# Row transposes of one chunk moved from TensorE to DMA, with all instruction lists in a new order, in an attention and quantised feed-forward kernel

## What was changed

`PE_ROWS` goes from six chunks to seven, so the four middle row tiles of chunk 6 take the way of chunks 0 to 5 (`hid_whole` on ScalarE, `hid_transpose` by DMA), and only chunk 7 keeps `hid_transposes` and `hid_copy`. One GpSimd wait is rewritten to match. The job lists of all five engines are put in another order, in the start-up, the repeated step and the finish. No other job is added or taken away. The core of the diff, with the end of the lists:

```diff
-        PE_ROWS = (NCH - 2) * TT
+        PE_ROWS = (NCH - 1) * TT
...
 # SyncE, finish
+                hid_transpose(6, 0)
                 y_transpose(7, 1, 0)
+                hid_transpose(6, 1)
                 y_transpose(7, 1, 1)
+                store(5, 0)
+                store(5, 3)
+                hid_transpose(6, 2)
+                hid_transpose(6, 3)
...
 # TensorE, finish
                 x1k_job(NCH - 1, 1, 0)
-                down(NCH - 3, 3)
-                hid_transposes(NCH - 2, 0)
                 x1k_job(NCH - 1, 1, 1)
                 gate_up(NCH - 1, 1, 0)
-                hid_transposes(NCH - 2, 1)
+                gate_up(NCH - 1, 1, 1)
                 down(NCH - 2, 0)
-                gate_up(NCH - 1, 1, 1)
                 gate_up(NCH - 1, 1, 2)
+                gate_up(NCH - 1, 1, 3)
                 down(NCH - 2, 1)
-                hid_transposes(NCH - 2, 2)
-                gate_up(NCH - 1, 1, 3)
                 down(NCH - 2, 2)
-                hid_transposes(NCH - 2, 3)
                 keep_busy(8)
+                hid_transposes(NCH - 1, 0)
                 down(NCH - 2, 3)
-                hid_transposes(NCH - 1, 0)
+                hid_transposes(NCH - 1, 1)
+                hid_transposes(NCH - 1, 2)
+                down(NCH - 1, 0)
+                down(NCH - 1, 1)
+                hid_transposes(NCH - 1, 3)
+                down(NCH - 1, 2)
+                down(NCH - 1, 3)
                 keep_busy(5)
...
 # ScalarE, finish
-                hid_copy(NCH - 2, 0)
...
+                hid_whole(NCH - 2, 0)
...
+                hid_whole(NCH - 2, 1)
...
                 hid_quantise(NCH - 2, 2)
+                hid_quantise(NCH - 2, 3)
                 silu(NCH - 1, 1, 0)
-                hid_copy(NCH - 2, 1)
-                hid_quantise(NCH - 2, 3)
+                hid_whole(NCH - 2, 2)
                 silu(NCH - 1, 1, 1)
-                hid_copy(NCH - 2, 2)
+                hid_whole(NCH - 2, 3)
                 silu(NCH - 1, 1, 2)
-                hid_copy(NCH - 2, 3)
...
 # GpSimd
-                pool.wait_ge(hT_ps, m * TT + j - 1 - PE_ROWS)
+                pool.wait_ge(s_hw, m * TT + j - 1)
...
 # VectorE, finish
+                hid_max(NCH - 2, 0, 1)
                 y_max(NCH - 1, 0)
...
                 down_scale(NCH - 3, 3)
-                hid_max(NCH - 2, 0, 1)
                 y_whole(NCH - 1, 1)
...
                 last_factor(NCH - 1, 2)
                 last_hidden(NCH - 1, 3)
+                down_scale(NCH - 2, 3)
                 last_max(NCH - 1, 1, 3)
```

More of the change, by code:

```diff
@@ L422, in start_up @@
+                y_transpose(3, 1, 0)
+                hid_transpose(2, 0)
+                store(1, 1)
+                hid_transpose(2, 1)
+                y_transpose(3, 1, 1)
+                store(1, 2)
                 store(1, 0)
[L423 to L426, removed]
+                hid_transpose(2, 2)
+                hid_transpose(2, 3)
+                load_x(7, 1)
+                store(1, 3)
@@ L868, in start_up @@
                 qkv_job(2, 0, "q1")
+                out_job(1, 0)
                 gate_up(0, 0, 1)
-                out_job(1, 0)
+                out_job(1, 1)
                 gate_up(0, 0, 2)
-                out_job(1, 1)
+                qkv_job(2, 0, "v1")
+                xa_job(1, 1)
+                x_transposes(3, 1, 0)
+                x_transposes(3, 1, 1)
                 gate_up(0, 0, 3)
[L874 to L877, removed]
                 y_job(1, 1, 0)
@@ L880, in start_up @@
                 y_job(1, 1, 1)
+                gate_up(1, 1, 0)
                 qkv_job(3, 1, "k0")
+                x1k_job(1, 1, 0)
                 qkv_job(3, 1, "q0")
-                x1k_job(1, 1, 0)
-                gate_up(1, 1, 0)
                 x1k_job(1, 1, 1)
-                down(0, 0)
[L887 to L893, removed]
+                gate_up(1, 1, 1)
+                qkv_job(3, 1, "v0")
+                out_job(2, 0)
+                gate_up(1, 1, 2)
+                out_job(2, 1)
+                qkv_job(3, 1, "k1")
+                gate_up(1, 1, 3)
+                xa_job(2, 0)
+                down(0, 0)
                 y_job(2, 0, 0)
                 down(0, 1)
-                qkv_job(3, 1, "k1")
+                qkv_job(3, 1, "q1")
                 down(0, 2)
-                qkv_job(3, 1, "q1")
                 y_job(2, 0, 1)
+                qkv_job(3, 1, "v1")
                 down(0, 3)
-                qkv_job(3, 1, "v1")
             def step(n, b):
@@ L918, in step @@
                 out_job(c[1], 0)
+                gate_up(c[2], p[2], 3)
                 out_job(c[1], 1)
-                gate_up(c[2], p[2], 3)
                 qkv_job(c[0], p[0], "v0")
+                qkv_job(c[0], p[0], "k1")
                 xa_job(c[1], p[1])
-                qkv_job(c[0], p[0], "k1")
+                down(c[3], 2)
                 y_job(c[1], p[1], 0)
-                down(c[3], 2)
                 qkv_job(c[0], p[0], "q1")
@@ L948, in finish @@
                 qkv_job(NCH - 2, 0, "q1")
-                out_job(NCH - 3, 1)
                 gate_up(NCH - 4, 0, 3)
                 qkv_job(NCH - 2, 0, "v1")
+                xa_job(NCH - 3, 1)
                 x_transposes(NCH - 1, 1, 0)
-                xa_job(NCH - 3, 1)
                 x_transposes(NCH - 1, 1, 1)
+                down(NCH - 5, 2)
                 y_job(NCH - 3, 1, 0)
-                down(NCH - 5, 2)
                 z_job(NCH - 1, 1)
                 down(NCH - 5, 3)
-                y_job(NCH - 3, 1, 1)
@@ L960, in finish @@
                 qkv_job(NCH - 1, 1, "k0")
                 qkv_job(NCH - 1, 1, "q0")
-                x1k_job(NCH - 3, 1, 0)
+                y_job(NCH - 3, 1, 1)
                 gate_up(NCH - 3, 1, 0)
                 qkv_job(NCH - 1, 1, "v0")
+                gate_up(NCH - 3, 1, 1)
+                x1k_job(NCH - 3, 1, 0)
+                qkv_job(NCH - 1, 1, "k1")
+                down(NCH - 4, 0)
                 x1k_job(NCH - 3, 1, 1)
-                gate_up(NCH - 3, 1, 1)
-                down(NCH - 4, 0)
+                gate_up(NCH - 3, 1, 2)
@@ L978, in finish @@
                 qkv_job(NCH - 1, 1, "v1")
-                down(NCH - 4, 3)
                 y_job(NCH - 2, 0, 1)
                 gate_up(NCH - 2, 0, 0)
+                down(NCH - 4, 3)
+                gate_up(NCH - 2, 0, 1)
                 x1k_job(NCH - 2, 0, 0)
+                x1k_job(NCH - 2, 0, 1)
                 down(NCH - 3, 0)
-                gate_up(NCH - 2, 0, 1)
-                x1k_job(NCH - 2, 0, 1)
+                gate_up(NCH - 2, 0, 2)
+                out_job(NCH - 1, 0)
@@ L1257, in start_up @@
                 x1k_copy(1, 1, 0)
+                hid_whole(0, 0)
+                exp_of(3, 1, "q0")
+                hid_quantise(0, 1)
                 x1k_copy(1, 1, 1)
-                phi_k(3, 0)
-                exp_of(3, 1, "q0")
                 nc.scalar.preload_act_table_set("silu_and_others")
                 silu(1, 1, 0)
+                silu(1, 1, 1)
+                hid_factor(0, 1)
+                hid_quantise(0, 2)
+                hid_whole(0, 1)
                 x1_high(2, 0)
-                hid_factor(0, 1)
-                hid_whole(0, 1)
                 x1_high(2, 1)
-                hid_quantise(0, 2)
+                phi_k(3, 0)
+                hid_quantise(0, 3)
                 hid_whole(0, 2)
-                silu(1, 1, 1)
-                hid_quantise(0, 3)
+                silu(1, 1, 2)
                 hid_whole(0, 3)
-                silu(1, 1, 2)
                 silu(1, 1, 3)
                 nc.scalar.preload_act_table_set("natural_log_exp_and_others")
-                first_inverse(3, 0)
-                hid_factor(1, 0)
                 exp_of(3, 1, "k1")
                 y_quantise(2, 0, 0)
+                hid_factor(1, 0)
+                first_inverse(3, 0)
                 hid_quantise(1, 0)
@@ L1342, in finish @@
                 silu(NCH - 4, 0, 0)
+                hid_whole(NCH - 5, 2)
+                x1_high(NCH - 3, 0)
                 silu(NCH - 4, 0, 1)
-                x1_high(NCH - 3, 0)
+                x1_high(NCH - 3, 1)
+                hid_whole(NCH - 5, 3)
                 nc.scalar.preload_act_table_set("natural_log_exp_and_others")
@@ L1391, in finish @@
+                hid_whole(NCH - 4, 2)
+                phi_k(NCH - 1, 1)
+                hid_whole(NCH - 4, 3)
                 silu(NCH - 3, 1, 3)
+                nc.scalar.preload_act_table_set("natural_log_exp_and_others")
+                exp_of(NCH - 1, 1, "q1")
+                hid_factor(NCH - 3, 0)
+                first_inverse(NCH - 1, 0)
+                y_quantise(NCH - 2, 0, 0)
+                hid_quantise(NCH - 3, 0)
+                hid_quantise(NCH - 3, 1)
+                first_inverse(NCH - 1, 1)
@@ L1539, in start_up @@
                 weight_quantise(6)
-                weight_whole(0)
+                weight_quantise(7)
```

(197 more changed lines are left out.)

424 lines of the change are left out of this document (189 added, 235 removed).

## The computation

```python
# x is 128 sequences of 32 tokens, 256 wide: 4,096 rows
h = x @ W_base.T + lora1(x)                 # adapter chosen per sequence
q, k, v = split(h @ W_qkv.T)                # linear attention, phi = elu + 1
attn = q * cumsum(k * v) / (q * cumsum(k) + eps)
x1 = x + attn @ W_out.T * HD ** (-0.5)
y = x1 @ W.T + lora2(x1)
# feed-forward: weights and activations rounded to 8-bit levels, one scale per row
gate, up = split(quant(y) @ quant(w_gate_up).T)       # 2 x 704 columns
hid = silu(gate) * up
out = x1 + quant(hid) @ quant(w_down).T
```

## Where the time went without the edit

| | |
|---|---|
| time, median of 3 runs | 306.67 us (305.2 to 306.9) |
| time of the profiled execution | 306.25 us |
| span of the profiled execution | 304.5 us |
| TensorE busy | 282.3 us (93%) |
| VectorE busy | 259.9 us (85%) |
| ScalarE busy | 241.1 us (79%) |
| GpSimd busy | 196.3 us (64%) |
| mean granted TensorE clock | 0.999 of full speed |

### Profiler output for the unedited kernel

The page is one execution under the profiler, slowest core; times in us unless marked ns, Lnnn a source line. Parts: engine busy times, 40 slices in busy tenths (PEclk is TensorE's granted clock), DMA queues, the critical chain, the costliest instruction groups (busy, mean ns, idle before and its releaser), DMA issues. The chain is left out here.

```text
span 304.5 us, 4851 instructions
## 1 busy us (share of the span) xinstructions
PE 282.3 (93%) x1529; PEld 212.0 (70%) x1529; DVE 259.9 (85%) x406; ACT 241.1 (79%) x391; POOL 196.3 (64%) x185
## 2 busy tenths in 40 slices
PE   8989889899999999998999899799899999799984
PEld 4867668687677767766876678578677677478552
DVE  3497789798899979996999699967989998977996
ACT  1635774575879889999999998789889999976972
POOL 1008539957494497568748863945893997687391
PEclk9999999999999999999999999999999999999999
DMA  7955000163301134511126020631101521322222
GB/s 224 350 126 173 1 0 2 36 199 96 71 0 32 31 53 112 72 34 43 45 60 165 2 52 1 121 77 38 26 2 36 139 46 43 69 62 65 66 70 87
DMA packets 48866, 22.27 MB, mean 73 GB/s; under 512 B 36221, under 2 KB 48458, under 8 KB 48842
## 3 DMA queue, kind: packets, MB, share of 16 engines
q1 hardware_dynamic: 48762, 21.91, 29.2%
q10 hardware_dynamic: 80, 0.07, 0.1%
HBM read 9.84 MB, written 4.20 MB: 46 GB/s over the span
## 5 line engine op out<-in xcount | busy, mean ns | idle before, releaser
L1504 POOL TENSOR_TENSOR shared<-shared 128x704 f32<-128x704 f32 x31 | 53.0, 1723 | 20.3 <-ACT shared L1148 20.2
L1952 DVE TENSOR_TENSOR shared<-sw_b,ps_gu 128x1408 f32<-128x1408 f32 x30 | 48.4, 1612 | 4.2 <-PE ps_gu L488 2.8
L488 PE MATMUL ps_front<-xT_hi,Wc_hi 128*128 128x512 f32 x96 | 42.5, 442 | 0.8 <-DVE kphi L1861 0.8
L488 PE MATMUL ps_gu<-W1T,shared 128*128 128x512 bf16 x180 | 40.6, 362 | 2.5 <-DMA shared<-yw 1.3
L488 PE MATMUL ps_front<-xT_hi,Wc_lo 128*128 128x512 f32 x96 | 37.9, 395 | 0.0
L488 PE MATMUL ps_front<-xT_lo,Wc_hi 128*128 128x512 f32 x96 | 37.9, 394 | 0.0
L1493 POOL TENSOR_TENSOR attn<-rcp,num 128x512 f32<-128x512 f32 x16 | 23.1, 1446 | 22.9 <-DVE rcp L1894 22.7
L1486 POOL TENSOR_TENSOR num<-qphi,kvsum 128x512 f32<-128x512 f32 x16 | 24.2, 1515 | 13.7 <-DVE kvsum L1883 11.8
L1148 ACT ACTIVATE shared<-shared,ymax 128x704 f32<-128x704 f32 x32 | 28.0, 879 | 6.1 <-DVE shared L1952 5.5
L488 PE MATMUL ps_front<-attn,WoT 128*128 128x256 f32 x128 | 30.8, 383 | 1.9 <-DVE x1f L1901 1.6
L488 PEld LDWEIGHTS ps_gu<-W1T,shared 128*128 128x128 bf16 x180 | 16.2, 97 | 23.0 <-issue 4.8
(11 more groups left out here) (201 smaller groups left out, 761.1 us busy)
## 6 DMA issues: line engine op xcount, KB each, us to landing
x_in<-in_x_dram SPq DMA_DIRECT2D x8, 512.0 KB, 5.4
out_dram<-shared SPq DMA_DIRECT2D x32, 128.0 KB, 1.9
shared<-in_L_ffn_w_gate_up_dram SPq DMA_DIRECT2D x1, 1408.0 KB, 9.1
shared<-in_L_attn_W_qkv_dram SPq DMA_DIRECT2D x3, 256.0 KB, 4.9
shared<-in_L_ffn_w_down_dram SPq DMA_DIRECT2D x1, 704.0 KB, 10.1
sw_b<-scale_dram SPq DMA_DIRECT2D x1, 704.0 KB, 3.9
shared<-hw SPq DMA_TRANSPOSE x24, 2.8
shared<-in_L_cond_Wt_dram SPq DMA_DIRECT2D x1, 256.0 KB, 3.5
```

The costliest lines, as they stand in the source:

```text
L488: return nc.tensor.matmul(o, lhsT, rhs, start=start, stop=stop)
L1504: nc.gpsimd.tensor_tensor(gu[:, j, F:F2], gu[:, j, F:F2], gu[:, j, 0:F], ALU.mult).then_inc(s_hid, 1)
L1952: V.tensor_tensor(gu[:, j, :], sw_b[:], gu_bank(m, j)[:, 0:F2], ALU.mult).then_inc(s_gu, 1)
```

## Forecast, written ahead of the run

TensorE was taken to bound the kernel until the last chunk, then VectorE and the last chunk's feed-forward latency. Gains of 1.0 us (transposes) and 0.9 us (hidden maximum), reordering at zero, summed to -1.9 us: 304.8 us, range 300.0 to 309.0 us.

## Measured

Slower: a run takes 1.7% more time than it did.

The changed kernel took 312.22 us (median of 4 runs, 309.06 to 315.13) beside 306.24 us for the kernel before. The ratio is 1.0173 with a 95% interval of 1.0126 to 1.0220, so it is slower by 1.3 to 2.2%. The profiled execution (315.13 us, span 313.3 us) is the longest of the four, with TensorE at its lower clock level in three short stretches; the ratio leaves it out.

What follows compares the result with a forecast made beforehand.

Steps and rivals of the forecast that it cites:

- the reordering: Repeated steps: new job order worth 1 to 2% either way, as TensorE has only 0.8 us idle there; put at zero.
- Two microseconds less on TensorE: Chunk 6: 24 of 36 transposes into ps_hT leave TensorE, 2.0 us; 1.0 us counted, before the last chunk's gate-up.
- The four tiles as mere filler in the last 20 us: Chunk 6's four tiles, last 20 us: only filler, though VectorE takes them in list order.
- the estimate of about 2 us later per tile: Chunk 6's down products: each about 2 us later after quantising, waiting 2.8 us for DMA instead of about half a microsecond.
- No gain on ScalarE: ScalarE, chunk 6: four copies of 0.892 us become four roundings of 0.866 us, gaining nothing.
- The hidden maximum: VectorE, ahead of the last y rounding: new order moves 0.98 us out of the chain; 0.9 us counted.
- The way to the other side: DMA queue at the end: y transpose waits 2.8 us behind a hidden transpose, about 309 us; slower overall had chance 0.30.

## Review

### Why the prediction was wrong

**The main cause.** The kernel became 1.73% slower because the new order of the lists makes TensorE wait. Either half of the new order did so without the DMA transposes; both halves together without them were not run. With the new order of start-up and repeated step alone, and chunk 6 still on TensorE, the kernel took 309.86 us beside 305.25 us. With the new order of the finish alone and chunk 6 still on TensorE it took 315.55 us beside 305.93 us, and with chunk 6 by DMA 312.42 us beside 305.25 us. The prediction had said that the reordering can be worth 1 to 2% either way and that any new wait on TensorE lengthens the run, and then put it at zero in the sum; this is the step that failed. TensorE's idle time over the whole trace was 22.2 us before. In the changed kernel's trace it was 29.7 us, 7.5 of the 8.8 us by which the span grew. With the new finish alone and chunk 6 on TensorE, at the full clock throughout, it was 28.5 us, 6.3 of 6.7 us.

**What the waits are.** TensorE takes its list in order, and before the change more independent work stood between a job and its consumer. The gate-ups of chunk 6 show two kinds in the changed kernel. The second waits 1.48 us for VectorE to empty the PSUM tile that both use, where no wait was: the x1k transposes and a down product had stood between them, and only a down product is left there. (Those x1k transposes had waited 1.09 us for ScalarE.) The first waits 1.55 us for its y transpose where it waited 0.78 us, because VectorE's rounding ahead of the transpose took 1.46 us instead of 0.42 us, beside a GpSimd product that began 0.1 us earlier. From 240 us up to the wait of the last chunk's first gate-up the waits grew from 2.05 to 7.32 us, which is 5.3 us; between chunk 4's y roundings and 240 us they had shrunk from 3.4 to 0.5 us. In the start-up, two products that need the low half of x wait 1.99 and 1.85 us where they waited 0.57 and 0.19 us. The Trainium skill, Perfetto Trace Analysis, section Optimization Strategy, says to find the gaps of the engine whose work one wants to speed up and to determine what blocks it at each. Here the growth of those gaps, 7.5 us over the whole trace, agrees with the loss. The chain of waits that ended last misled: a store stood in it for 3.97 us, and issuing it earlier won nothing (313.12 us beside 305.25 us).

**Two microseconds less on TensorE, of which one was to count ahead of the last chunk's gate-up.** The work fell as forecast, from 3.0 to 1.0 us of transposes into ps_hT. The gain did not come. With chunk 6 moved to DMA and the old order kept, the kernel took 313.14 us beside 305.25 us. The last chunk's first gate-up began 0.83 us earlier in that run, but so did the y rounding that it waits for, and a lead of 0.8 us was there at chunk 5 already, before any of the four tiles. It came from a wait for a DMA transpose of an earlier chunk at about 197 us, 1.57 us in the kernel before, that this run happened not to have (a run of the same early order, of 308.98 us, had it, 1.46 us). So the term of 1.0 us measured about nothing, and behind the last y rounding TensorE waited 4.84 us for the first transfer.

**The four tiles as mere filler in the last 20 us.** They are filler only if nothing urgent stands behind them. With chunk 6 by DMA in the old order the last chunk's second and third gate-up stood behind the down product that waited, and the lower clock after the wait added 2.0 us (2.56 + 2.17 - 2 x 1.36). With the new order behind that point, where the gate-ups stand ahead of the down products, and the old order kept up to there, the kernel took 308.98 us beside 305.93 us. So with the old order ahead of it the way by DMA cost 3 to 8 us, by the order of the last jobs, and the estimate of about 2 us later per tile, off the path, was the second term that missed. Inside the new finish the two ways are alike, 2.4% and 3.0% slower with intervals that overlap; why the difference vanishes there was not tried.

**No gain on ScalarE.** Right for the busy time (892 ns for a copy, 874 ns for a rounding). Missed was that a rounding now waits 1.5 us for the transfer of the tile two before it, as the two share a buffer.

**The hidden maximum, 0.9 us less ahead of the last y rounding.** The two y roundings of the last chunk came 3.45 us apart where it had been 4.08 us, so about 0.6 us was won there, but the pair came 7 us late.

**The way to the other side: a y transpose that waits behind a hidden transpose on the queue, for about 309 us.** The direction was right and the mechanism was not. In the changed kernel the y transposes of the last chunk were issued at 287.55 and 290.99 us, and the y roundings that they need ended at 287.52 and 290.97 us, so they waited for nothing on the queue. Hidden transposes did get in each other's way: that of the third tile of chunk 5 was issued behind that of the fourth, and TensorE waited 1.17 us for it.

**What stays open.** The two reordered parts do not add up: 4.6 us (1.49%) for the start-up and step, 7.2 us (2.39%) for the finish, 1.73% or 5.3 us for the change. In the new finish GpSimd waits for VectorE's inverse at about 205 us in any case, 5.2 us when the early part is old and 2.1 us when it is new, so about 3 us of an early delay may vanish there. The changed kernel with one store moved had 2.55%, close to the finish alone, and the runs of the changed kernel spread from 309 to 315 us, so why its own 1.73% is lower was not settled. No single list was exchanged by itself, so which engine's order costs most is not shown.

### What to carry to other kernels

When a change comes with a new order of every list, the order is a change of its own: count, at each place where the busy engine waits for another one, what independent work stood in the gap before and whether it is still there. A transfer by DMA that replaces work of the busy engine can only pay if nothing urgent stands behind its consumer on any in-order list; in no run here did it pay. Adding up the waits of the engine that sets the pace told more here than the chain that ended last.

### What the runs showed of the hardware

TensorE's granted clock fell to 0.50, the lower of its two levels (1.2 of 2.4 GHz), not only in the wait of 4.84 us (from 286.6 to 293.4 us) but also right behind a wait of 1.85 us (from 93.4 to 96.8 us of the changed kernel). Timeline of the changed kernel ahead of that wait and behind it, the same kind of product:

```profile
89.24 0.28 PE L492 MATMUL ps_front<-W2T_hi,x1T_lo 128*128 128x256 f32 x1
...
95.74 0.42 PE L492 MATMUL ps_front<-W2T_hi,x1T_lo 128*128 128x256 f32 x1
```

It does not fall each time: in the run with only the finish reordered a wait of 2.17 us at 196 us was followed by no fall, and the granted clock was 1.00 from 195 to 215 us. In the run with only the start-up and step reordered, the wait of 1.86 us at the same place of the list was followed by none either. The four runs of the changed kernel, 309.06 to 315.13 us, had mean granted clocks of 0.984 to 0.999, where the kernel before stayed between 305.2 and 306.9 us. The longest had the lowest clock, but the one at 0.999 took 311.15 us and the shortest had 0.994, so the clock is not all of the spread. The Trainium skill, TensorE: Matmul & The Clock Gate, section HAM oscillation, tells of matmul bursts that start at the lower clock after waits for DMA. The wait of 4.84 us agrees with it (gate-ups of 2.56 and 2.17 us behind it, 1.36 us ahead of it).

The y rounding of VectorE (SBUF to SBUF, 128x512) took 0.40 to 0.43 us in most places, and 0.95 to 1.46 us in five places of the two kernels. In each of the five a GpSimd instruction was running when it began, and it ended 0.27 to 0.29 us behind the end of that instruction. Where VectorE began first, as at 67.50 us before with GpSimd from 67.67 us on, it took 0.41 us. It also took 0.40 us where a pair of GpSimd's short 128x2 products was under way (166.40 and 199.49 us after). The Trainium skill, SBUF — State Buffer, section SBUF: two separate sides, says that VectorE, in a mode that uses two ports, and GpSimd share a port pair, which whoever starts first holds for the whole instruction. The five long roundings agree with it; which mode the rounding ran in, no run here shows.

The issue of a DMA transpose mostly kept SyncE's queue for 1.2 us, and that of a store for 0.3 to 0.6 us, apart from the 2.8 us (median) until a transpose has landed, so each transpose on the queue delays the next issue by that much.
